# Expert results scattered to a table by token and choice and loaded plainly, with a new order of work in attention and in the first shared blocks

**Profile.** One profiled execution on the slowest core, in us unless ns is written; L12 is line 12 of the kernel. 1 busy time (PEld: TensorE's weight loads), 2 busy tenths in 40 slices (PEclk: granted clock), 3 DMA queues, 4 the chain that ended last, 5 costly groups with the idle time before them and its releaser, 6 DMA issues.

```text
span 1037.0 us, 29413 instructions
## 1 busy us (share of the span) xinstructions
PE 909.3 (88%) x10110; PEld 800.0 (77%) x10111; DVE 623.7 (60%) x1146; ACT 630.0 (61%) x1442; POOL 292.4 (28%) x411
## 2 busy tenths in 40 slices
PE   3788788788788777699899999999999999999993
PEld 3677677677677656588788999989889998888882
DVE  4899999999888856996332332333323323325655
ACT  2888888888887845466445545555555455554440
POOL 5133343343333221003111211211212112006775
PEclk9899999999999957899899999999999999999997
DMA  3233433433222113446311111111111111115664
GB/s 107 74 113 109 128 121 106 130 118 93 71 73 71 53 52 104 132 143 216 100 52 52 45 46 51 48 54 40 51 51 43 48 50 50 43 32 171 208 207 127
DMA packets 78916, 92.89 MB, mean 90 GB/s; under 512 B 9656, under 2 KB 72000, under 8 KB 78848
## 3 DMA queue, kind: packets, MB, share of 16 engines
q1 hardware_dynamic: 70240, 72.26, 22.1%
q0 software_dynamic: 6816, 18.62, 6.4%
q10 hardware_dynamic: 1792, 1.09, 0.4%
HBM read 62.84 MB, written 29.10 MB: 89 GB/s over the span
## 4 chain that ended last, share of the span: by engine, by line
PE 43%; POOL 7%; DVE 6%; issue 3%; DMA 2%; SPq 0%; ACT 0%; POOLq 0%; DVEq 0%
PE ps L91 14%; PE ps L93 14%; PE ps L92 14%; POOL w_h L946 3%; POOL w_l L946 3%; PE ps L1224 2%; DMA b_sb<-in_w 1%; DVE yg L1066 1%; DVE w_l L1133 1%; DVE yg L1061 1%; DVE a_l L1129 1%; DVE og L1141 1%; DVE og L1107 0%; ACT w_h L985 0%; DMA w_l<-ydisp,pos_all 0%
## 5 line engine op out<-in xcount | busy, mean ns | idle before, releaser
L971 ACT ACTIVATE a<-ps,b_sb 128x256 f32<-128x256 f32 x312 | 130.8, 471 | 172.0 <-PE ps L93 172.0
L1129 DVE TENSOR_TENSOR a_l<-a,a_h 128x2048 f16<-128x2048 f32 x54 | 123.8, 2293 | 104.1 <-ACT a_h L981 104.0
L91 PE MATMUL ps<-xbt_h,w_h 128*128 128x256 f16 x624 | 171.5, 275 | 4.5 <-DVE xbt_l L1181 4.5
L92 PE MATMUL ps<-xbt_l,w_h 128*128 128x256 f16 x624 | 171.4, 275 | 0.0
L93 PE MATMUL ps<-xbt_h,w_l 128*128 128x256 f16 x624 | 171.4, 275 | 0.0
L93 PE MATMUL ps<-w_h,a_l 128*128 x624 | 170.1, 273 | 0.0
L92 PE MATMUL ps<-w_l,a_h 128*128 x624 | 170.1, 273 | 0.0
L91 PE MATMUL ps<-w_h,a_h 128*128 x624 | 170.1, 273 | 0.0
L405 ACT ACTIVATE w_h<-ps,mx 128x128 f32<-128x128 f32 x512 | 144.1, 395 | 17.3 <-DVE mx L488 16.4
L1181 DVE TENSOR_TENSOR xbt_l<-ps,xbt_h 128x512 f16<-128x512 f32 x39 | 27.0, 692 | 205.4 <-ACT xbt_h L977 205.4
L593 PE MATMUL ps<-ident,w_h 128*128 128x128 f32 x512 | 88.6, 300 | 37.2 <-ACT w_h L405 37.0
(11 more groups left out here) (203 smaller groups left out, 2514.5 us busy)
## 6 DMA issues: line engine op xcount, KB each, us to landing
ydisp<-og SPq DMA_DIRECT2D x39, 256.0 KB, 2.1
stage<-in_w SPq DMA_DIRECT2D x16, 512.0 KB, 4.0
b_sb<-in_w SPq DMA_DIRECT2D x16, 512.0 KB, 5.2
xs<-in_x SPq DMA_DIRECT2D x32, 128.0 KB, 2.0
cs<-in_ctx SPq DMA_DIRECT2D x32, 128.0 KB, 2.1
xr<-in_x SPq DMA_DIRECT2D x32, 128.0 KB, 2.3
x_dram<-x SPq DMA_DIRECT2D x32, 128.0 KB, 2.1
xrow<-xn SPq DMA_DIRECT2D x32, 128.0 KB, 1.7
```

Source lines behind the costliest of these rows:

```text
L91: eng.matmul(out, stationary[0], moving[0], start=start, stop=False)
L92: eng.matmul(out, stationary[0], moving[1], start=False, stop=False)
L971: ins = act.activation(a32[:, f * R:(f + 1) * R], h_ps(f), ACT.Silu, scale=1 / WSCALE, bias=b1_sb[:, bass.ds(own_e * FB + f, 1)] if is_exp ...
L1129: dve.tensor_tensor(a[par][1][:], a32[:], a[par][0][:], ALU.subtract).then_inc(a_ready, 1)
```

**Timings so far.**

| | us |
|---|---|
| median of 3 runs | 1039.63 (1038.13 to 1040.25) |
| profiled execution, own time | 1038.8 |
| its span | 1037.0 |
| PE busy | 909.3 (88%) |
| DVE busy | 623.7 (60%) |
| ACT busy | 630.0 (61%) |
| POOL busy | 292.4 (28%) |

**Task.**

```python
def _L0_xattn_ref(query, key, value, w_q, b_q, w_k, b_k, w_v, b_v, w_o, b_o):
    q = proj(query, w_q, b_q)
    k = proj(key, w_k, b_k)
    v = proj(value, w_v, b_v)
    scores = jnp.einsum('bhqd,bhkd->bhqk', q, k) / jnp.sqrt(jnp.float32(D_K))
    attn = jax.nn.softmax(scores, axis=-1)
    out = jnp.einsum('bhqk,bhkd->bhqd', attn, v)
    return out @ w_o.T + b_o
def _moe_forward(x3, Wg, W1, b1, W2, b2, Ws1, bs1, Ws2, bs2):
    probs = jax.nn.softmax(x @ Wg, axis=-1)
    vals, idx = jax.lax.top_k(probs, TOP_K)
    weights = vals / (jnp.sum(vals, axis=-1, keepdims=True) + EPS)
    cw = jnp.zeros((T, E), dtype=x.dtype).at[jnp.arange(T)[:, None], idx].set(weights)
    act = jax.nn.silu(jnp.einsum('th,ehf->tef', x, W1) + b1)
    y = jnp.einsum('tef,efh->teh', act, W2) + b2
    out = jnp.einsum('te,teh->th', cw, y)
    shared = jax.nn.silu(x @ Ws1 + bs1) @ Ws2 + bs2
    out = out + SHARED_SCALE * shared
x = x + jnp.tanh(g_xattn[0]) * _L0_xattn_ref(_layernorm(x), ctx_1024, ctx_1024, ...)
x = x + jnp.tanh(g_ffn[0]) * _moe_forward(_layernorm(x), ...)
```

**Patch.** Expert results: each of the 39 results goes from SBUF by two indirect transfers of 128 rows, issued by POOL, to row 2 x token + choice of the new table y_choice; empty rows get an index beyond the table and are dropped by the bounds check. A second list, put_all, holds these rows. It comes from the same matmuls that find the token of each slot: first and second choices are summed apart in two PSUM banks, and second choices carry their token number plus one. In the back, SP loads each unit with two plain transfers, where POOL gathered with four indirect ones. Front: each pair of calls of lanes() moves one step later on DVE, and so does its matmul on PE; token_table() runs in step 6 behind that step's split of a, and the first expert's rows are copied from PSUM inside ACT's step 7. Attention: the same operations in another order in a step. DVE normalizes block t at the end of step t (before: in step t+1), takes logits and weight splits earlier and each pair of norm operations together; PE projects the queries of block t+2 ahead of turn(t, 2) and has three attend() calls in a row at the end; ACT takes acts ahead of expo(t, 2).

```diff
-    ydisp = nc.dram_tensor("ydisp", (NSTEP * R, D), F32, kind="Internal").ap()
+    y_choice = nc.dram_tensor("y_choice", (T * TOPK, D), F32, kind="Internal").ap()
...
                     act.activation(ot[0][:], ot_ps, ACT.Copy).then_inc(ot_hi, 1)
-                if live(t, NB):
-                    expo(t, par, 2)
-                    turned(t, 1)
                 b = t + 2
                 if live(b, NB):
                     act.wait_ge(acts_mm, b + 1)
                     wait(act, v_mm, b - 1)
                     act.activation(acts[par][0][:], turn_ps, ACT.Copy).then_inc(acts_hi, 1)
+                if live(t, NB):
+                    expo(t, par, 2)
+                    turned(t, 1)
                 if live(t, NB):
                     expo(t, par, 3)
                     turned(t, 2)
@@ -499,15 +499,8 @@
                     dve.wait_ge(gate_ready, 1)
                 if live(t, NB):
                     maxima(t, par, 0)
+                if live(t, NB):
                     maxima(t, par, 1)
-                b = t - 1
-                if live(b, NB):
-                    dve.wait_ge(av_mm, GRP * b + GRP)
-                    dve.reciprocal(rec[:], av_ps[:, :, DH]).then_inc(norm_self, 1)
-                    dve.wait_ge(norm_self, b + 1)
-                    wait(dve, ot_mm, b)
-                    dve.tensor_tensor(on[:].rearrange("p (h w) -> p h w", h=NH), av_ps[:, :, 0:DH],
-                                      rec[:].unsqueeze(2).to_broadcast([P, NH, DH]), ALU.mult).then_inc(on_ready, 1)
                 b = t - 2
                 if live(b, NB):
                     dve.wait_ge(oproj_mm, b + 1)
@@ -516,6 +509,11 @@
                     wait(dve, xn2_ready, b - 1)
                     dve.scalar_tensor_tensor(out=x2[par][:], in0=o_ps, scalar=v["tgate"][:, 0:1], in1=xr[par][:],
                                              op0=ALU.mult, op1=ALU.add).then_inc(x2_ready, 1)
+                b = t - 4
+                if live(b, NB):
+                    dve.wait_ge(lr_mm, b + 1)
+                    dve.tensor_scalar(v["logits"][:, bass.ds(b, 1), :].rearrange("p n e -> p (n e)"), logit_ps,
+                                      1 / WSCALE, None, ALU.mult).then_inc(lr_ready, 1)
                 b = t + 1
                 if live(b, NB):
                     dve.wait_ge(q_hi, b + 1)
@@ -528,59 +526,59 @@
                     ins.then_inc(qk_ready, 1)
                 if live(t, NB):
                     maxima(t, par, 2)
-                b = t - 2
-                if live(b, NB):
-                    dve.wait_ge(x2_ready, b + 1)
-                    dve.bn_stats(st2[par][:], x2[par][:]).then_inc(ln2_self, 1)
                 if live(t, NB):
...
                     dve.scalar_tensor_tensor(out=chunk_to(b, o, 1), in0=stage[o][:], scalar=WSCALE,
                                              in1=chunk_to(b, o, 0), op0=ALU.mult, op1=ALU.subtract)\
                        .then_inc(w_split[o], 1)
+                b = t + 2
+                if live(b, NB):
+                    dve.wait_ge(acts_hi, b + 1)
+                    dve.tensor_tensor(acts[par][1][:], turn_ps, acts[par][0][:], ALU.subtract).then_inc(acts_ready, 1)
+                if live(t, NB):
+                    turned(t, 0)
+                b = t - 1
+                if live(b, NB):
+                    dve.wait_ge(ot_hi, b + 1)
+                    dve.tensor_tensor(ot[1][:], ot_ps, ot[0][:], ALU.subtract).then_inc(ot_ready, 1)
+                b = t - 2
+                if live(b, NB):
+                    dve.wait_ge(x2_ready, b + 1)
+                    dve.bn_stats(st2[par][:], x2[par][:]).then_inc(ln2_self, 1)
+                    wait_apart(dve, spare, ln2_self, b + 1)
+                    dve.bn_aggr(mv2[par][:], st2[par][:]).then_inc(ln2_stats, 1)
+                if live(t, NB):
+                    turned(t, 1)
+                b = t + 3
+                if live(b, NB):
+                    dve.wait_ge(in_loaded[o], 32 * half(b, o) + 32)
+                    wait(dve, xn_ready, b - 1)
+                    dve.bn_stats(st1[o][:], xs[o][:]).then_inc(ln1_self, 1)
+                    wait_apart(dve, spare, ln1_self, b + 1)
+                    dve.bn_aggr(mv1[o][:], st1[o][:]).then_inc(ln1_stats, 1)
+                if live(t, NB):
+                    turned(t, 2)
+                if live(t, NB):
+                    turned(t, 3)
+                b = t - 3
+                if live(b, NB):
+                    dve.wait_ge(xnt_hi, b + 1)
+                    dve.tensor_tensor(xnt[o][:, 1], xnt_ps, xnt[o][:, 0], ALU.subtract).then_inc(xnt_ready, 1)
+                b = t + 1
+                if live(b, NB):
+                    dve.wait_ge(v_hi, b + 1)
+                    dve.tensor_tensor(vals[o][1][:], v_ps.rearrange("p (h w) -> p h w", h=NH),
+                                      vals[o][0][:, :, 0:DH], ALU.subtract).then_inc(v_ready, 1)
+                if live(t, NB):
+                    dve.wait_ge(av_mm, GRP * t + GRP)
+                    dve.reciprocal(rec[:], av_ps[:, :, DH]).then_inc(norm_self, 1)
+                    wait_apart(dve, spare, norm_self, t + 1)
+                    wait(dve, ot_mm, t)
+                    dve.tensor_tensor(on[:].rearrange("p (h w) -> p h w", h=NH), av_ps[:, :, 0:DH],
+                                      rec[:].unsqueeze(2).to_broadcast([P, NH, DH]), ALU.mult).then_inc(on_ready, 1)
             steps(dve, FIRST, LOOPS, LAST, step)
 
         @block.tensor
@@ -676,9 +674,13 @@
                     for k in range(KB):
                         three(pe, v_ps, parts(acts[o], KB + k), parts(wa, WV, k), k == 0, False)
                     pe.matmul(v_ps, ones[:], bias[:, WV, :], start=False, stop=True).then_inc(v_mm, 1)
-                if live(t, NB):
+                b = t + 2
+                if live(b, NB):
+                    pe.wait_ge(acts_ready, b + 1)
+                    project(b, par, 0, WQ)
+                if live(t, NB):
+                    turn(t, 2)
                     attend(t, 0, par)
-                    turn(t, 2)
                 b = t - 3
                 if live(b, NB):
                     pe.wait_ge(xn2_ready, b + 1)
@@ -689,19 +691,13 @@
                         ins = pe.transpose(xnt_ps[:, k, :], xn2[o][:, k * P:(k + 1) * P], ident[:])
                     ins.then_inc(xnt_mm, 1)
                 if live(t, NB):
-                    attend(t, 1, par)
-                if live(t, NB):
                     turn(t, 3)
                 b = t + 2
                 if live(b, NB):
-                    pe.wait_ge(acts_ready, b + 1)
-                    project(b, par, 0, WQ)
-                if live(t, NB):
+                    project(b, par, KB, WK).then_inc(qk_mm, 1)
+                if live(t, NB):
+                    attend(t, 1, par)
                     attend(t, 2, par)
-                b = t + 2
-                if live(b, NB):
-                    project(b, par, KB, WK).then_inc(qk_mm, 1)
-                if live(t, NB):
                     attend(t, 3, par)
             steps(pe, FIRST, LOOPS, LAST, step)
 
...
-        tok_all = buf("tok_all", [P, SLOTS], U32)
+        tok_all, put_all = buf("tok_all", [P, SLOTS], U32), buf("put_all", [P, SLOTS], U32)
         pos, lane, slot = (buf(n, [P, NT]) for n in ("pos", "lane", "slot"))
...
+        tokens_used, puts_used = sem("tokens_used"), sem("puts_used")
-        token_ps = ps[:, 7, 0:SLOTS]
+        token_ps = [ps[:, bank, 0:SLOTS] for bank in (7, 4)]
...
                                      v["b2"][e].partition_broadcast(P)).then_inc(v["expert_b_loaded"], 16)
-                b = j - 1
-                if is_expert(b):
-                    sp.wait_ge(y_used, b + 1)
-                    sp.dma_start(v["ydisp"][bass.ds((b - NFRONT) * R, R), :].rearrange("(i p) d -> p i d", i=GB),
-                                 og[o][:]).then_inc(y_stored[o], 16)
                 if isinstance(j, int) and j == BACK:
                     sp.wait_ge(h_mm, FB // 2 * BACK)
                     for i in range(2):
                         sp.wait_ge(og_stored[i], 16 * GB * NFRONT // 2)
                     for i in range(2):
                         load_pair(i)
+                    for i in range(2):
+                        sp.wait_ge(y_stored[i], 16 * GB * ((NSTEP + 1 - i) // 2))
+                    for u in range(4):
+                        load_unit(u)
                 b = j - 1
                 if is_back(b):
                     i, u = b - BACK, 2 * (b - BACK)
                     if i + 2 < NBACK:
                         load_pair(i + 2)
+                        load_unit(u + 4)
+                        load_unit(u + 5)
                     sp.wait_ge(pair_ready, i + 1)
                     store_og(u, i, v["out_rows"], og_of(u))
                     sp.wait_ge(y_used, b + 1)
@@ -895,6 +893,13 @@
...
                                  v["xnt_dram"][(group(b) * GB + i) * P:(group(b) * GB + i + 1) * P, :]).then_inc(xg_loaded[par], 16)
+
```

(142 more changed lines are left out.)

5 lines of the change are left out of this document (removed).

**Effect.**

| | before | after |
|---|---|---|
| median, us | 1038.88 (1037.79 to 1040.25, 4 runs) | 1011.42 (1010.69 to 1012.57, 4 runs) |
| span of the profiled execution, us | 1037.0 | 1010.1 |
| mean granted clock | 0.953 | 0.975 |

A forecast was written before the change was run, and what follows sets the result against it. The prediction took POOL's gathers to bound the back and DVE to be nearly full in front and attention; 19.5 (back) + 4.5 (front) + 6 (attention) = 30 us off 1039.6 gave 1009.6 us, range 996 to 1023.

The forecast's parts named there:

- Attention: Attention stage: little to win while weights are split; normalizing during PE's next scores fills a DVE gap; 6 us off.
- Front: Routing before the expert blocks: first pair of lanes no longer ahead of the second split of a; 4.5 us off.
- the wait of the first expert gather: Front: the longer token table comes later and the first expert gather may wait for it; no separate size.
- Expert blocks: Expert blocks: scatters cost POOL about two issues per block, where it has room; counted as nothing.
- Back: Back: plain loads replace POOL's gathers, so PE runs through and the end comes at 1017.5; 19.5 us off.
- the tail of the sum: End of the back: after PE's last layer at 1014.2, one last sum of 0.75 us and 2.6 us following.
- The bandwidth: Back: same bytes in some 77 us instead of 98, expected to hold; late loads were part of the slower case.

The follow-up runs named there:

- the expert half alone: The changed kernel with attention in the order of before; scatter, table, front and back as changed: 1023.11 us against 1040.12, ratio 0.984.

**Why the total was right and its terms were not.**

**Attention (forecast 6 us off, measured 12.0 in the trace and 12.7 with its order alone): mechanism right, size half of the measured one.** The forecast said that order could win little while weights are split and DVE is full, and that normalizing a block at the end of its step would fill DVE's wait for the next scores. Both hold. From the normalization of block 0 to that of block 18 the steps took 11.09 us each before and 11.06 after; from block 19 to block 31 they took 11.0 and 10.29, so 8.5 us of the gain lie in these twelve steps. Moving only the normalization, in the old kernel, gave 10 us (1029.6 against 1039.6). Before, DVE stood idle for the next scores 9 times between 240 and 360 us, 10.9 us in all; that row of the trace alone would have given a larger term than the 6 us that were guessed.

A part came with TensorE's clock. These are windows of one step each, before (length; busy time of PE, PEld, DVE, ACT, POOL; granted clock, DMA share, GB/s):

```profile
270.97:281.92 10.95, 8.72 (x144) 7.59 (x144) 9.52 (x25) 8.93 (x28) 4.02 (x6) 1.00 0.24 73
281.92:293.56 11.64, 9.99 (x144) 8.60 (x144) 9.57 (x25) 8.96 (x28) 4.02 (x6) 0.85 0.23 70
293.56:304.50 10.94, 8.72 (x144) 7.59 (x144) 9.51 (x25) 8.92 (x28) 4.03 (x6) 1.00 0.22 72
```

A step with a stretch at 1.2 GHz (mean 0.85) took 0.7 us longer with the same work, and before, every fourth step was one; after, the mean clock over the late steps is 0.99 against 0.92. At full clock a late step still fell from 10.9 us to mostly between 10.2 and 10.6. No run separates the two parts, but the trace bounds them: of ten late steps (110.5 us before, 103.7 after) two were slow ones before, so an estimate of 1.4 of these 6.8 us is the clock and the rest the filled gap. In the early steps the sign is the other way: at full clock they took 10.9 us before and mostly 11.0 to 11.3 after, and they break even only because one of 18 was slow after, and five before.

**Front (forecast 4.5 us off, measured 3.1 us longer up to the first expert matmul): wrong.** The forecast had DVE's second split of a (the low part of the hidden activations) earlier, once the first pair of calls of lanes(), a routing operation, no longer stands ahead of it. It came: 22.8 us behind the first router operation instead of 28.5. The forecast also named the wait of the first expert gather for the later token table as a risk, and priced it too low: PE stood 6.8 us. The chain is the token table on DVE, now 14 operations in 3.6 us, behind the seventh split of a and not at the end of the sixth step, then POOL:

```profile
471.85 0.20 DVE L1090 CAST put_all<-yg 128x78 uint32<-128x78 f32 x1
471.97 2.35 DVE L1151 SCALAR_TENSOR_TENSOR w_l<-b_sb,w_h 128x1024 f16<-128x1024 f32 x2
```
```profile
472.20 1.03 POOL L940 COPY tokg<-tok_all 128x2 uint32<-128x2 uint32 x1 [87.31 <-DVE put_all L1090]
473.53 1.88 POOL L943 DMA_INDIRECT xb<-xrow,tokg  x1 [0.30 <-POOL tokg L940]
475.72 0.95 POOL L943 DMA_INDIRECT xb<-xrow,tokg  x1 [0.30 <-issue]
476.67 0.19 POOL L940 COPY tokg<-tok_all 128x2 uint32<-128x2 uint32 x1
```
```profile
480.14 1.12 PE L1238 MATMUL ps<-ident,xb 128*128 128x128 f32 x4 [6.78 <-DMA xb<-xrow,tokg]
```

From the finished table to the first transpose pass 8.1 us. With the first expert's rows gathered by a fixed list, so that they need no table, the kernel took 1003.7 us, 7.8 less, and the front took 95.7 us in the trace, 5.4 less than before. So without this wait the forecast's 4.5 would have come. Of the 7.8 us, 6.4 are the wait itself; behind it PE also ran until 484.6 at 1.2 GHz.

A part of the chain is POOL itself. Its copy takes 1.03 us here and 0.19 four microseconds later, its first gather 1.88 against 0.95: an estimate of 1.8 of PE's 6.8 us. Both start while DVE splits a weight chunk, an operation with two inputs in SBUF. The back of the kernel before has the same pattern, with DVE's split of a, first POOL, then DVE:

```profile
942.95 0.95 POOL L946 DMA_INDIRECT w_h<-ydisp,pos_all  x1 [0.30 <-issue]
944.20 2.84 POOL L946 DMA_INDIRECT w_h<-ydisp,pos_all  x1 [0.30 <-issue]
947.34 0.95 POOL L946 DMA_INDIRECT w_h<-ydisp,pos_all  x1 [0.30 <-issue]
```
```profile
943.92 2.29 DVE L1129 TENSOR_TENSOR a_l<-a,a_h 128x2048 f16<-128x2048 f32 x1 [7.25 <-ACT a_h L981]
```

Seven of the 64 gathers there took 1.9 to 2.8 us where most took 0.95. Each of the seven starts inside another split of a and ends 0.82 us behind the end of that split; gathers that started ahead of a split, or within 0.03 us of its start, took 0.94 to 1.02. The seven together took 9.3 us more than at 0.95 each, so a part of what the old back lost to its gathers was waiting for DVE. The Trainium skill's GPSIMD Engine Reference, section "Key points", says that GpSimd shares its SBUF interfaces with VectorE and contends with DVE instructions that have two SBUF inputs; by that rule, the trace agrees. No run took DVE's operation away, so the link rests on these coincidences and not on an experiment.

**Expert blocks (forecast: nothing): 2.9 us shorter.** The scatters cost nothing there: POOL is busy 40.7 us in the 100 us from 600 to 700 instead of 18.9, and PE has no gap in either kernel. The 2.9 us are the first block, and they are 2.9 with the expert half alone as well. Before, PE ran its first expert matmuls at 1.2 GHz, up to 0.42 us each, behind a wait of 4.5 us for xbt_l (the low part of the expert's rows); after, the longest takes 0.273 us, since PE's stretch at 1.2 GHz ends at 484.6, ahead of the first expert matmul at 488.0. So this gain is one of clock and not of the scatter: the slow stretch moved into the front.

```profile
496.97 0.39 PE L91 MATMUL ps<-xbt_h,w_h 128*128 128x256 f16 x1 [4.54 <-DVE xbt_l L1181]
497.15 0.42 PE L92 MATMUL ps<-xbt_l,w_h 128*128 128x256 f16 x1
```

**Back (forecast 19.5 us off, measured 15.1): mechanism right, the tail of the sum too small.** The forecast said that POOL's 64 gathers set the end, that they vanish, and that PE then runs through. That is what happened: PE had no gap from the first back matmul at 913.4 to its last at 1002.7, 89.4 us, where the forecast had 89.1. The error is the tail. The forecast took one sum of 0.75 us behind PE's last layer. But DVE splits the last block's a at 995.0 to 997.2, and its list then holds the sums of the last two blocks, 10.2 us without a wait for another engine, so it ends 4.6 us behind PE. With the last block's weighted sums left out the kernel took 1007.9 us, 3.6 less. The bandwidth, which the forecast named as a way to a slower end, held: the load of the first units was there when DVE wanted it, and from 940 to 980 the DMA share is 0.80 at 258 GB/s.

**The main cause of the measured 27 us** is two separate things that add. One is taking the 64 indirect gathers out of the end: with the expert half of the change alone the kernel took 1023.1 us against 1040.1 (ratio 0.984), and its back was 15 us shorter. The other is the new order of attention: alone it gave 1027.0 us (0.9878), most of it by the one moved normalization (alone 0.9903). That the total fell within 2 us of the forecast was luck in the terms: attention gave 6 more, the front and the back 12 less, and the expert blocks 2.9 that the forecast put at nothing.

**What to carry to other kernels.**

An indirect gather that can start only when the last producer is done belongs on the producer's side: as a scatter issued as each result is finished it hides behind compute if the issuing engine has room there (here POOL was busy 39% of the time from 500 to 900 us, 19% before), and the loads behind it become plain. When an engine's limit is removed from the end of a kernel, add up what each other in-order engine still has in its list behind its last dependency, not only the last operation. In a software pipeline, put work whose inputs are ready where the engine waits for another. One such move on one engine gave 10 us here; but the whole list reordered on one engine alone cost 70 us, where the same reorder on all three engines gives 12.7, since the waits of the other lists still followed the old order. And price a wait with what follows it: the stretch at 1.2 GHz behind a gap of PE counts too.

**What the runs showed that was not expected.**

- The new order of DVE's attention list by itself took the kernel from 1039.6 to 1110.0 us, though it has the same operations as the order that gains.
- An indirect scatter with a bounds check costs POOL as much as a gather of the same rows: about 1.0 us each (78 of either took 78.4 and 78.1 us).
- A small shift of work moved the granted clock of a whole stage: with the normalization moved the late attention steps have 0.98 where they had 0.92.
- Seven of POOL's 64 gathers in the old back took 1.9 to 2.8 us instead of 0.95; each had started inside a DVE split with two inputs in SBUF and ended 0.82 us behind it.
